# A decoder kernel with three lanes: score maxima carried into the stacks in two halves, own buffers for the third and fourth decay matrix, and a new instruction order with 288 unread products

## Chip, cores and metric

The kernel runs on one core of one Trainium2 chip. The metric is device time in microseconds; lower is better. Its engines are TensorE (PE in the profile, PEld for its weight loads), VectorE (DVE), ScalarE (ACT), GpSimd (POOL) and SyncE (SP), which here issues every transfer.

## The reference

32 sequences of 128 tokens by 128 features go through two decoder layers. Each sublayer's output is normalised (layer norm) after its residual is added.

```python
# layer 0
x = norm(mamba(x))            # x + out_proj(y * silu(z)), state space scan over 128 steps, 4 heads
x = norm(x + cross(x, ctx))   # one head, masked keys
x = norm(x + choice(x))       # 8 experts, each takes its 32 best tokens of a sequence, hidden 512
# layer 1
x = norm(x + linear(x))       # linear attention, 16 heads of 8
x = norm(x + heads(x, ctx))   # cross attention, 16 heads of 8, softmax over 128 keys
x = norm(x + mixture(x))      # 6 experts, 2 per token, hidden 256
```

The scan is computed in closed form: for each sequence and head a 128 by 128 matrix of decays, exp of sums of log decays between two steps, multiplied into the Gram matrix of C and B.

## The kernel before

**Tiles and lanes.** The 32 sequences are eight tiles of four (512 columns). A tile runs through 110 steps on TensorE, 84 on VectorE, 86 on ScalarE, 19 on GpSimd and 12 on SyncE. Tile n uses the buffers of lane n % 3 and is the lane's pass n // 3. So tiles 0, 3, 6 follow one another in lane 0, tiles 1, 4, 7 in lane 1, and 2, 5 in lane 2. A tile's input is loaded when its predecessor in the lane has made its last attention values (`load_next`), and its first normalisation waits until the predecessor's output rows are made.

**The order.** The order of each engine's steps over all tiles is written out in `TURNS`, a string per engine. Each digit is a turn: the next step of that tile, in the order of the list given to `run`. In TensorE's string `h` and `m` are unread products: `filler` multiplies constants into bank 2 or 3 and nobody reads the result. There are 252 of them (132 h, 120 m). Everything is in order on each engine: a step that waits holds up what stands behind it.

**Banks.** Every lane has two PSUM banks of its own (0 and 1); bank 2 (`bank_heads`) and bank 3 (`bank_mamba`) are shared by the lanes.

**The decay matrices.** For each of the four sequences GpSimd (`m_rd(b)`, L1665) multiplies a triangle by the log decays of 4 heads, TensorE (`m_seg(b)`, L566) sums them with a product, ScalarE (`m_l(b)`, L1490) takes Exp, VectorE (`m_mix(b)`, L1123) multiplies by the Gram matrix, TensorE (`m_yb(b)`, L579) applies it. `m_rd` writes one of two buffers, `PT[b % 2]`, so `m_rd(2)` waits for `m_seg(0)` and `m_rd(3)` for `m_seg(1)`.

**The heads attention.** Queries and keys are split into three bf16 parts each and stacked through DRAM into `QS` and `KS` (48 rows per head, two sets of stacks for all lanes). `x_max(n)` on TensorE (L810), n = 0 to 7, makes the scores of half a sequence's heads into two banks each, and 16 reductions on VectorE (`x_max(n)`, L954) take the negative maxima. Then comes the shift: TensorE transposes the maxima (`x_nmt`, L819), VectorE rounds them to bf16 and subtracts to get the rest (`x_shift`, L1318 and L1320), and SyncE carries both into rows 48 and 49 of the query stacks (`stack_shift`, L443). After that `x_weights(n)` (L836), n = 0 to 7, makes the shifted scores with 50 rows, `x_p` on ScalarE (L1560) takes Exp and `x_values` (L850) multiplies by the values. In the list `x_nmt` stands between `x_max(7)` and `x_weights(0)`:

```python
pe.wait_ge(counted["x_amax"][g], nth(i, g, "x_amax", 4 * GB - 1))      # x_nmt: all 16 maxima
pe.wait_ge(shift_in[number(i, g) % SETS], 32 * (number(i, g) // SETS) + 32)   # x_weights(0)
```

**Other lines named below.** L491 is every transpose of a tile (out of `R`: the tile's first step), L695 the up-projections of the choice experts (`f_up`, eight of them; tile 0 alternates between two banks, the others use one), L714 their down-projections, L726 the product that scatters them back (`f_add`), L634 the output projections, with `w_lout` that of the linear attention (`l_out`), L907 and L922 the up- and down-projections of the mixture's experts (`e_up`, ScalarE's Gelu at L1581; `e_down`). ScalarE's functions here are Exp, Tanh, Ln, a Gelu with the tanh approximation (choice, L1516) and Gelu (mixture), and a table load goes ahead of a function whose table isn't in place.

## Time and profile before

| | |
|---|---|
| median of 3 runs | 882.45 us (882.3 to 882.89) |
| the profiled execution's own time | 882.2 us |
| its span, first to last instruction | 880.4 us |
| TensorE busy | 810.1 us, 92% |
| TensorE weight loads | 557.8 us, 63% |
| VectorE busy | 603.3 us, 69% |
| ScalarE busy | 468.2 us, 53% |
| GpSimd busy | 286.7 us, 33% |
| mean granted TensorE clock | 0.995 |

Busy time is the time in which at least one instruction of the engine is recorded as running. TensorE's products are pipelined and their ends are modelled, so the records of two products overlap. "Waits" name who released an engine from idle time. The granted clock is a share of full speed.

### The profile page before, as it was taken

Reading aid. Unit: us, or ns where it says so; the run is one execution under the profiler, and the core shown is the slowest. Engines: PE = TensorE matmul, PEld = TensorE weight load, DVE = VectorE, ACT = ScalarE, POOL = GpSimd, SP = SyncE. Lnnn points to the kernel's source line nnn. Section 1 sums busy time; section 2 is a strip of 40 time slices with the busy share of each in tenths; the row PEclk is TensorE's granted clock in tenths of the full one; section 3 lists DMA queues with packets and bytes.
Section 4 is the critical chain, followed back from the end, with each engine's and each line's share of the span. In section 5 each row is a group of like instructions: output and inputs, shape, how many; then the busy total and the mean of one; then the engine's idle time right before and its main releaser. Section 6 shows DMA issues by size and latency. Waiting matters only on the chain.

```text
span 880.4 us, 20805 instructions
## 1 busy us (share of the span) xinstructions
PE 810.1 (92%) x8111; PEld 557.8 (63%) x8150; DVE 603.3 (69%) x1990; ACT 468.2 (53%) x863; POOL 286.7 (33%) x385
## 2 busy tenths in 40 slices
PE   5899999999999999999999999998999899899996
PEld 2457756866765657666775658666775567566645
DVE  4785598377677877587866777677679874557443
ACT  3463651654576534846366544865554545753732
POOL 2442452151416404452055402453416404310200
PEclk9999999999999999999999999999999999999998
DMA  8300022032102220024001320002301210320000
GB/s 313 123 1 14 24 66 57 16 73 65 45 4 74 44 66 3 2 76 118 1 16 44 67 73 1 16 13 73 96 15 50 68 44 4 74 72 1 27 1 13
DMA packets 23742, 42.89 MB, mean 49 GB/s; under 512 B 3150, under 2 KB 17116, under 8 KB 21852
## 3 DMA queue, kind: packets, MB, share of 16 engines
q1 hardware_dynamic: 23644, 41.55, 16.8%
q8 instruction: 65, 1.06, 0.5%
q14 instruction: 33, 0.27, 0.1%
HBM read 26.60 MB, written 14.68 MB: 47 GB/s over the span
## 4 chain that ended last, share of the span: by engine, by line
PE 35%; DVE 10%; ACT 7%; issue 2%; POOL 1%; POOLq 0%; DVEq 0%; ACTq 0%
PE bank L907 6%; PE bank L922 6%; PE bank L695 3%; PE bank L714 3%; PE bank L496 2%; PE bank L491 2%; PE bank L634 2%; ACT HF L1581 1%; PE bank_heads L850 1%; ACT L1581 1%; DVE st L961 1%; PE bank L679 1%; PE bank L566 1%; DVE R L1388 1%; POOL sm L1623 1%
## 5 line engine op out<-in xcount | busy, mean ns | idle before, releaser
L1623 POOL TENSOR_TENSOR sm<-sm,neg_half 128x4 f32<-128x4 f32 x56 | 59.2, 1058 | 368.0 <-DVE sm L975 355.8
L1581 ACT ACTIVATE HF<-bank,w_columns 128x512 f32<-128x512 f32 x90 | 61.3, 686 | 89.6 <-PE bank L907 89.4
L907 PE MATMUL bank<-T,w_we 128*128 128x512 f32 x180 | 97.2, 624 | 9.5 <-ACT HF L1581 9.5
L922 PEld LDWEIGHTS bank<-w_we,HF 128*128 128x128 f32 x720 | 85.5, 192 | 13.2 <-issue 12.0
L922 PE MATMUL bank<-w_we,HF 128*128 128x128 f32 x720 | 88.8, 277 | 0.4 <-DVE R L1388 0.4
L1665 POOL TENSOR_SCALAR PT<-w_shapes,sm 128x128 f32<-128x128 f32 x128 | 51.5, 426 | 90.0 <-DVE sm L1095 76.6
L1686 POOL TENSOR_SCALAR HF<-w_shapes,sm 128x128 f32<-128x128 f32 x64 | 50.0, 799 | 83.9 <-DVE sm L1224 83.9
L954 DVE TENSOR_REDUCE sm<-bank 128x4 f32<-128x512 f32 (+1 forms) x104 | 65.4, 644 | 14.6 <-PE bank_heads L810 3.9
L1388 DVE SCALAR_TENSOR_TENSOR R<-bank,sm,R 128x128 f32<-128x128 f32 x180 | 50.4, 340 | 33.6 <-PE bank L922 33.6
L695 PE MATMUL bank<-A,w_w 128*128 128x128 f32 x480 | 67.9, 284 | 5.5 <-ACT HF L1516 4.9
L695 PEld LDWEIGHTS bank<-A,w_w 128*128 128x128 f32 x480 | 58.7, 191 | 16.0 <-ACT HF L1516 9.6
L714 PE MATMUL bank<-w_w,HT 128*32 128x128 f32 x1024 | 60.0, 274 | 0.8 <-ACT HF L1516 0.8
L714 PE MATMUL bank<-w_w,HF 128*32 128x128 f32 x1024 | 60.0, 274 | 0.0
L714 PEld LDWEIGHTS bank<-w_w,HT 128*32 128x32 f32 x1024 | 54.4, 110 | 5.3 <-issue 3.6
L714 PEld LDWEIGHTS bank<-w_w,HF 128*32 128x32 f32 x1024 | 54.3, 110 | 0.0
L1450 ACT ACTIVATE X<-R,sm 128x128 f32<-128x128 f32 x48 | 23.6, 491 | 44.9 <-DVE sm L984 44.7
L1630 POOL TENSOR_SCALAR X<-R,mv,sm 128x128 f32<-128x128 f32 x48 | 40.9, 852 | 8.5 <-POOL sm L1623 7.0
L907 PEld LDWEIGHTS bank<-T,w_we 128*128 128x128 f32 x180 | 27.6, 192 | 22.8 <-ACT HF L1581 18.7
L1421 ACT ACTIVATE A<-bank 128x512 f32<-128x512 f32 (+1 forms) x40 | 23.8, 597 | 33.3 <-PE bank L491 13.5
L961 DVE BATCH_NORM_STATS2 st<-R 128x6 f32<-128x128 f32 x192 | 41.3, 276 | 0.0
L1560 ACT ACTIVATE PT<-bank 128x512 f32<-128x512 f32 x64 | 35.2, 595 | 7.7 <-PE bank L836 7.5
L1560 ACT ACTIVATE HT<-bank 128x512 f32<-128x512 f32 x64 | 34.9, 597 | 3.7 <-PE bank L836 3.6
(242 smaller groups left out, 1843.9 us busy)
## 6 DMA issues: line engine op xcount, KB each, us to landing
KS<-k_parts SPq DMA_DIRECT2D x16, 384.0 KB
w_w<-in_w_w SPq DMA_DIRECT2D x2, 2048.0 KB, 11.6
k_parts<-PT SPq DMA_DIRECT2D x16, 256.0 KB, 2.4
q_parts<-HT SPq DMA_DIRECT2D x8, 384.0 KB, 2.6
QS<-q_parts SPq DMA_DIRECT2D x16, 192.0 KB
A<-in_x SPq DMA_DIRECT2D x8, 256.0 KB, 3.6
CT<-in_ctxT SPq DMA_DIRECT2D x8, 256.0 KB
A<-in_ctx SPq DMA_DIRECT2D x8, 256.0 KB, 2.9
```

The costliest lines, as they stand in the source:

```text
L695: last = mm(bank[g][choice_bank(i, g, e)][:, f * P:(f + 1) * P], wt["w1"][:, e, f * P:(f + 1) * P], A[6 + e // 4][g][:, e % 4, :], start=T ...
L714: last = mm(bank[g][1][32 * q:32 * q + 32, b * P:(b + 1) * P], hid, wt["w2"][:, 4 * half + q, f, :], start=(f == 0), stop=(f == FT0 - 1), ...
L907: mm(bank[g][up_bank(i, g, n)][:], wt["we1"][:, e, f * P:(f + 1) * P], flat(T[g]), start=True, stop=True).then_inc(counted["e_up"][g], 1)
L922: last = mm(bank[g][down_bank(i, g, e)][:, b * P:(b + 1) * P], HF[e % 2][g][:, f, b * P:(b + 1) * P], wt["we2"][:, e, f, :], start=(f == 0 ...
L954: return dve.tensor_reduce(out_, in_, AX.X, op, negate=negate)
L961: last = dve.bn_stats(st6[g][:, b, :], src[:, b, :])
L1388: last = dve.scalar_tensor_tensor(R[g][:, b, :], bank[g][down_bank(i, g, e)][:, b * P:(b + 1) * P], sm[6][g][:, b * NE1 + e:b * NE1 + e + ...
L1560: act.activation(weights(g, n), bank[g][n % 2][:], ACT.Exp).then_inc(counted["x_p"][g], 1)
L1581: act.activation(HFW[g][:, 2 * (e % 2) + f, :], bank[g][up_bank(i, g, n)][:], ACT.Gelu, bias=col["b1"][:, n:n + 1]).then_inc(counted["e_ac ...
L1623: pool.tensor_tensor(sm[6][g][:, first:first + GB], sm[7][g][:, 0:GB], neg_half[:], ALU.pow)\
L1665: last = pool.tensor_scalar(PT[b % 2][g][:, h, :], tri, sm[5][g][:, b * HS + h:b * HS + h + 1], 0.0, ALU.mult, ALU.add)
L1686: last = pool.tensor_scalar(HFW[g][:, h, b * P:(b + 1) * P], tok_row, sm[0][g][:, n:n + 1], sm[0][g][:, 8 + n:9 + n], ALU.is_equal, ALU.mult)
```

## The change

The kernel computes the same. What differs:

- **Maxima in two halves.** The shift is made for the first two sequences of a tile (the first 8 reductions) and for the last two. `x_nmt(0)` stands behind `x_max(3)`, `x_shift(0)` behind the eighth reduction, `x_nmt(1)` behind `x_weights(0)`. `x_nmt(1)` uses bank 2. `x_max(4)` waits for the eighth reduction and `x_max(5)` also for the first shift. `x_weights(0)` waits for the first half's two transfers and for the 15th of the 16 reductions, `x_weights(4)` for the second half's two transfers; `x_values(0)` waits until the second half's shift has been read out of bank 2. From the ninth reduction on the three score banks rotate with an offset of one (`scores_bank`). There are 4 transfers per tile instead of 2, each half as large. The parts lie in another buffer (`HFW` instead of `HTW`).
- **Own decay buffers.** `m_rd(2)` and `m_rd(3)` write `A[6]` and `A[7]`; `m_rd` waits for the decays alone. `m_seg(3)` now stands ahead of `m_yb(1)` in TensorE's list.
- **A new order** for all five engines: TensorE has 888 turns of steps and 288 unread products (115 h, 173 m) instead of 880 and 252, VectorE 680 turns instead of 672, SyncE 104 instead of 96; ScalarE keeps 688 and GpSimd 152. Behind the last turn of tile 5 on TensorE there stood 41 turns and 45 unread products; now 125 turns and 91 unread products stand there. The last lines of TensorE's string are in the diff.

```diff
--- before.py
+++ after.py
@@ -117,42 +117,43 @@
 
 TURNS = {
...
-        "766775677mm77mm77mm77m77mm77m777mm7mm7mmmmmmmmmmmmmmmm7mm7m777hhhhhhh7hhhhh77777777777777777"
...
+        "mmmmmmmmmm66mm66mm666mmmm7676767m66677676767m67677777mm77mm77mm77677mm77m777mm7mm7mmmmmmmmmmmmmmmm7mm7m7"
+        "77hhhhhhh7hhhhh77777777777777777"
...
@@ -234,7 +235,7 @@
         q_out = {part: [stack.enter_context(nc.semaphore(f"q_out_{part}{g}")) for g in range(LANES)] for part in "hml"}
         k_out = [stack.enter_context(nc.semaphore(f"k_out{g}")) for g in range(LANES)]
         stack_in = [stack.enter_context(nc.semaphore(f"stack_in{n}")) for n in range(SETS)]
-        shift_in = [stack.enter_context(nc.semaphore(f"shift_in{n}")) for n in range(SETS)]
+        shift_in = [[stack.enter_context(nc.semaphore(f"shift_in{half}_{n}")) for n in range(SETS)] for half in range(2)]
         lane_free = [stack.enter_context(nc.semaphore(f"lane_free{g}")) for g in range(LANES)]
 
 
@@ -319,7 +320,7 @@
         MB = [PTW[g][0:1, 1, W // 2:W].bitcast(BF16) for g in range(LANES)]
         topv = lane("topv", [32, CAP])
         topi = lane("topi", [32, CAP], U32)
-        nmp = [[HTW[g][0:NH, n, 0:W // 2].bitcast(BF16) for g in range(LANES)] for n in range(2)]
+        nmp = [[HFW[g][0:NH, n, 0:W // 2].bitcast(BF16) for g in range(LANES)] for n in range(2)]
         bank_heads, bank_mamba = (stack.enter_context(nc.psum_tensor(name, [P, W], F32))
                                   for name in ("bank_heads", "bank_mamba"))
         bank = [[stack.enter_context(nc.psum_tensor(f"bank{g}{k}", [P, W], F32)) for k in range(2)]
@@ -344,9 +345,17 @@
 
             return QS[number(i, g) % SETS], KS[number(i, g) % SETS]
 
+        def scores_bank(n):
+
+            return (n + 1 + n // 8) % 3
+
         def weights(g, n):
 
             return (PTW, HTW)[n % 4 // 2][g][:, n % 2, :]
+
+        def decays(g, b):
+
+            return PT[b][g] if b < 2 else A[4 + b][g]
 
         def gate_rows(g, k, count):
 
@@ -437,11 +446,15 @@
                             .then_inc(stack_in[number(i, g) % SETS], 16)
                 return step
 
-            def stack_shift(i, g):
-                for n, part in enumerate("hl"):
-                    sp.wait_ge(*at(i, g, f"x_nm_{part}"))
-                    sp.dma_start(stacks(i, g)[0][KROWS + n:KROWS + n + 65:64], nmp[n][g])\
-                        .then_inc(shift_in[number(i, g) % SETS], 16)
+            def stack_shift(half):
+                cols = slice(2 * P * half, 2 * P * half + 2 * P)
+
+                def step(i, g):
+                    for n, part in enumerate("hl"):
+                        sp.wait_ge(*at(i, g, f"x_nm_{part}{half}"))
+                        sp.dma_start(stacks(i, g)[0][KROWS + n:KROWS + n + 65:64, :, cols], nmp[n][g][:, cols])\
+                            .then_inc(shift_in[half][number(i, g) % SETS], 16)
+                return step
 
             def store(i, g):
                 sp.wait_ge(*at(i, g, "n5_row1"))
@@ -462,7 +475,7 @@
                 load_weights(part)
             run(sp, "sp", [
                 load_ctx_rows, k_to_dram, stack_k, q_to_dram("h"), q_to_dram("m"), stack_q("h"), q_to_dram("l"),
-                stack_q("m"), stack_q("l"), stack_shift, load_next, store,
+                stack_q("m"), stack_q("l"), stack_shift(0), stack_shift(1), load_next, store,
             ])
             for g in range(LANES):
                 sp.wait_ge(lane_free[g], 16 * len(range(g, tiles, LANES)) + 16)
@@ -563,7 +576,7 @@
                     pe.wait_ge(counted["m_rd"][g], nth(i, g, "m_rd", b))
                     if b >= 2:
                         pe.wait_ge(counted["m_l"][g], nth(i, g, "m_l", b - 2))
-                    mm(bank[g][1 - b % 2][:], strict, PTW[g][:, b % 2, :],
+                    mm(bank[g][1 - b % 2][:], strict, flat(decays(g, b)),
                        start=True, stop=True).then_inc(counted["m_seg"][g], 1)
                 return step
 
@@ -801,32 +814,38 @@
                         if ahead(i, g):
                             pe.wait_ge(*at(*ahead(i, g), "x_sum3"))
                         last_read[2] = at(i, g, "x_sum3")
+                    if n == 5:
+                        pe.wait_ge(*at(i, g, "x_nm_l0"))
                     if n >= 1:
-                        pe.wait_ge(counted["x_amax"][g], nth(i, g, "x_amax", 2 * n - 2))
+                        pe.wait_ge(counted["x_amax"][g], nth(i, g, "x_amax", 2 * n - 1 if n == 4 else 2 * n - 2))
                     q_set, k_set = stacks(i, g)
                     for m in range(4):
                         for j in range(2):
                             rows = slice(64 * j, 64 * j + KROWS)
-                            last = mm(bank[g][(2 * n + j + 1) % 3][:, m * P:(m + 1) * P],
+                            last = mm(bank[g][scores_bank(2 * n + j)][:, m * P:(m + 1) * P],
                                       q_set[rows, 4 * s + m, b * P:(b + 1) * P],
                                       k_set[rows, 4 * s + m, b * P:(b + 1) * P], start=True, stop=True)
                     last.then_inc(counted["x_a"][g], 1)
                 return step
 
-            def x_nmt(i, g):
-                pe.wait_ge(counted["x_amax"][g], nth(i, g, "x_amax", 4 * GB - 1))
-                for b in range(GB):
-                    last = tr(bank[g][0][0:NH, b * P:(b + 1) * P], sm[0][g][:, b * NH:(b + 1) * NH], ident)
-                last.then_inc(sig("x_nmt", g), 1)
+            def x_nmt(half):
+
+                def step(i, g):
+                    pe.wait_ge(counted["x_amax"][g], nth(i, g, "x_amax", 8 * half + 7))
+                    for b in range(2 * half, 2 * half + 2):
+                        last = tr(bank[g][2 * half][0:NH, b * P:(b + 1) * P], sm[0][g][:, b * NH:(b + 1) * NH], ident)
+                    last.then_inc(sig(f"x_nmt{half}", g), 1)
+                return step
 
             def x_weights(n):
 
                 b, s = n // 2, n % 2
 
                 def step(i, g):
+                    if n % 4 == 0:
+                        pe.wait_ge(shift_in[n // 4][number(i, g) % SETS], 32 * (number(i, g) // SETS) + 32)
                     if n == 0:
-                        pe.wait_ge(shift_in[number(i, g) % SETS], 32 * (number(i, g) // SETS) + 32)
-                        pe.wait_ge(*at(i, g, "x_nm_l"))
+                        pe.wait_ge(counted["x_amax"][g], nth(i, g, "x_amax", 4 * GB - 2))
                     else:
                         pe.wait_ge(counted["x_p"][g], nth(i, g, "x_p", 2 * n - 1))
                     q_set, k_set = stacks(i, g)
@@ -842,6 +861,8 @@
                 b, s = n // 2, n % 2
 
                 def step(i, g):
+                    if n == 0:
+                        pe.wait_ge(*at(i, g, "x_nm_l1"))
                     if s == 0 and b:
                         pe.wait_ge(*at(i, g, f"x_sum{b - 1}"))
                     pe.wait_ge(counted["x_p"][g], nth(i, g, "x_p", 2 * n + 1))
@@ -926,11 +947,11 @@
 
             run(pe, "pe", [
                 m_xt, m_proj, m_xs1, m_bc, m_dtt, m_dt, m_gram, m_z0, m_rows, m_z1, m_seg(0), m_seg(1), m_yb(0),
-                m_seg(2), m_yb(1), m_seg(3), m_yb(2), m_yb(3), m_out, c_kt, c_xt, c_q, c_scores, c_pt, c_ot, c_out,
+                m_seg(2), m_seg(3), m_yb(1), m_yb(2), m_yb(3), m_out, c_kt, c_xt, c_q, c_scores, c_pt, c_ot, c_out,
...
-                x_max(3), x_max(4), x_max(5), x_max(6), x_max(7), x_nmt, x_weights(0), x_weights(1), x_values(0), x_weights(2), x_values(1),
+                x_max(3), x_nmt(0), x_max(4), x_max(5), x_max(6), x_max(7), x_weights(0), x_nmt(1), x_weights(1), x_values(0), x_weights(2), x_values(1),
...
@@ -1308,17 +1329,21 @@
                     dve.wait_ge(counted["x_a"][g], nth(i, g, "x_a", n // 2))
                     b, s, j = n // 4, n % 4 // 2, n % 2
                     first = NH * b + 8 * j + 4 * s
-                    rsum(sm[0][g][:, first:first + 4], seqs(bank[g][(n + 1) % 3][:]), ALU.max, negate=True)\
+                    rsum(sm[0][g][:, first:first + 4], seqs(bank[g][scores_bank(n)][:]), ALU.max, negate=True)\
                         .then_inc(counted["x_amax"][g], 1)
                 return step
 
-            def x_shift(i, g):
-
-                dve.wait_ge(*at(i, g, "x_nmt"))
-                dve.tensor_copy(nmp[0][g][:], bank[g][0][0:NH, :]).then_inc(sig("x_nm_h", g), 1)
-                dve.wait_ge(*at(i, g, "x_nm_h"))
-                dve.tensor_tensor(nmp[1][g][:], bank[g][0][0:NH, :], nmp[0][g][:], ALU.subtract)\
-                   .then_inc(sig("x_nm_l", g), 1)
+            def x_shift(half):
+                cols = slice(2 * P * half, 2 * P * half + 2 * P)
+
+                def step(i, g):
+                    rows = bank[g][2 * half][0:NH, cols]
+                    dve.wait_ge(*at(i, g, f"x_nmt{half}"))
+                    dve.tensor_copy(nmp[0][g][:, cols], rows).then_inc(sig(f"x_nm_h{half}", g), 1)
+                    dve.wait_ge(*at(i, g, f"x_nm_h{half}"))
+                    dve.tensor_tensor(nmp[1][g][:, cols], rows, nmp[0][g][:, cols], ALU.subtract)\
+                       .then_inc(sig(f"x_nm_l{half}", g), 1)
+                return step
 
             def x_div(half):
                 def step(i, g):
@@ -1401,8 +1426,8 @@
...
-                x_qparts, x_max(0), x_max(1), x_max(2), x_max(3), x_max(4), x_max(5), x_max(6), x_max(7), x_max(8),
-                x_max(9), x_max(10), x_max(11), x_max(12), x_max(13), x_max(14), x_max(15), x_shift, x_div(0),
+                x_qparts, x_max(0), x_max(1), x_max(2), x_max(3), x_max(4), x_max(5), x_max(6), x_max(7), x_shift(0), x_max(8),
+                x_max(9), x_max(10), x_max(11), x_max(12), x_max(13), x_max(14), x_max(15), x_shift(1), x_div(0),
...
             ])
@@ -1656,13 +1681,10 @@
             def m_rd(b):
 
                 def step(i, g):
-                    if b < 2:
-                        pool.wait_ge(*at(i, g, "m_decay"))
-                    else:
-                        pool.wait_ge(counted["m_seg"][g], nth(i, g, "m_seg", b - 2))
+                    pool.wait_ge(*at(i, g, "m_decay"))
                     apart(pool)
                     for h in range(HS):
-                        last = pool.tensor_scalar(PT[b % 2][g][:, h, :], tri,
+                        last = pool.tensor_scalar(decays(g, b)[:, h, :], tri,
                                                   sm[5][g][:, b * HS + h:b * HS + h + 1], 0.0, ALU.mult, ALU.add)
                     last.then_inc(counted["m_rd"][g], 1)
                 return step
```

## Rows read from the trace of the kernel before

**Rows 1.** Busy us (and instructions) of each engine in four windows, granted clock, DMA.

```profile
core 0: us, PE busy (x) PEld busy (x) DVE busy (x) ACT busy (x) POOL busy (x), PEclk, DMA share, GB/s
345.00:446.00 101.00, 95.85 (x1002) 67.67 (x997) 74.23 (x250) 57.21 (x107) 29.48 (x40) 1.00 0.16 43
...
547.00:648.00 101.00, 94.46 (x981) 67.59 (x973) 71.59 (x243) 61.28 (x112) 42.24 (x55) 1.00 0.17 46
...
749.00:823.00 74.00, 69.54 (x556) 46.89 (x548) 45.89 (x135) 41.65 (x68) 10.53 (x11) 0.98 0.17 44
823.00:881.00 58.00, 46.39 (x386) 29.41 (x390) 22.75 (x100) 21.37 (x39) 8.86 (x9) 0.95 0.04 15
```

**Rows 2.** Chain that ended last, in time: start us, us, what; landmarks of tiles 3 to 7.

```profile
536.72 1.92 PE bank L922 x16
...
637.07 2.02 PE bank L922 x16
639.09 0.91 PE bank L695 x8
...
721.55 0.97 PE bank L695 x8
```

**Rows 3.** Timeline around tile 7's shift (start us, us, instruction), and L443's transfers.

```profile
810.75 1.29 DVE L954 TENSOR_REDUCE sm<-bank 128x4 f32<-128x512 f32 x2
...
812.46 0.60 PE L819 MATMUL bank<-w_shapes,sm 128*16 128x128 f32 x4
...
813.10 0.68 DVE L1318 CAST HT<-bank 16x512 bf16<-16x512 f32 x1 [1.06 <-PE bank L819]
813.80 1.21 SPq L443 DMA_DIRECT2D QS<-HT  x2
813.81 0.68 DVE L1320 TENSOR_TENSOR HT<-bank,HT 16x512 bf16<-16x512 f32 x1
...
817.42 0.40 PE L836 MATMUL bank<-QS,KS 50*128 50x128 bf16 x8
...
L443 SPq DMA_DIRECT2D QS<-HT x16: 495/506/641, 161.0 to 814.5; - x16
```

**Rows 4.** Timeline of TensorE at landmarks of tile 0, then of tile 7.

```profile
79.75 0.72 PE L695 MATMUL bank<-A,w_w 128*128 128x128 f32 x5
...
95.53 0.72 PE L726 MATMUL bank<-A,HF 128*128 128x128 f32 x5
...
119.64 1.04 PE L634 MATMUL bank<-w_lout,A 128*128 128x128 f32 x7
...
143.60 0.23 PE L810 MATMUL bank<-KS,QS 48*128 48x128 bf16 x1
...
159.62 0.60 PE L819 MATMUL bank<-w_shapes,sm 128*16 128x128 f32 x4
...
740.73 2.02 PE L726 MATMUL bank<-A,HF 128*128 128x128 f32 x16 [0.47 <-ACT A L1539]
...
769.52 1.16 PE L634 MATMUL bank<-w_lout,A 128*128 128x128 f32 x8 [0.39 <-ACT A L1421]
...
792.95 0.23 PE L810 MATMUL bank<-KS,QS 48*128 48x128 bf16 x1
```

**Rows 5.** Waits: engine, line, released by: us in total, times, longest us.

```profile
POOL PT L1665 <- PE bank L566: 13.3, 7, 3.9
```

**Rows 6.** ScalarE's table loads by line (first and last of 11), and its timeline at 819.

```profile
L1581 ACT ACT_TABLE_LOAD x17 | 21.8, 1283 | 0.3
...
L1572 ACT ACT_TABLE_LOAD x1 | 1.3, 1283 | 0.0
...
818.97 1.28 ACT L1581 ACT_TABLE_LOAD   x1
820.26 0.69 ACT L1581 ACTIVATE HF<-bank,w_columns 128x512 f32<-128x512 f32 x1
```

**Rows 7.** Timeline of TensorE: a run of unread products.

```profile
22.33 3.40 PE L483 MATMUL bank_heads<-w_shapes 128*128 128x512 bf16 x15
```

More of the change, by code:

```diff
@@ L103 @@
     "linear_dve": "l_kmin l_kf l_qmin l_qf l_kvm0 l_zm0 l_kvm1 l_zm1 l_den l_rec l_att",
[L104 to L105 removed]
+    "heads_pe": "x_v0 x_v1 x_xt x_q x_nmt0 x_nmt1 x_rows0 x_rows1 x_at x_out0 x_out1",
+    "heads_dve": "x_v_sb x_q_r1 x_q_m x_q_l x_nm_h0 x_nm_l0 x_nm_h1 x_nm_l1"
                  + " x_rden0 x_att0 x_rden1 x_att1",
@@ L130 @@
-        "766775677mm77mm77mm77m77mm77m777mm7mm7mmmmmmmmmmmmmmmm7mm7m777hhhhhhh7hhhhh77777777777777777"
+        "0mmmmmmm000hh0h00hh02hh20hhhhhhhhhhhhhhhhh000hh0000hhh0hh010m0111010hhh01110hh0hh01hhhhhhhhhhh10hh0h01h0"
+        "1111hhhhhhhhhhh0hhhhhh01000110000000010020011212010222121010hhhhhhhhhhhh0101h120hh02102hhhhh220hh021hhhh"
+        "hh1hhhh2112h21212010101102100120102010100210001002m00200100100mmmm000110202m21mm10mm010012mmmm100mm01010"
+        "00mm0002mm0002010120210101120212m12223123332311233221332211133113311313113121133111312133mm32213121132m3"
@@ new lines @@
+        "1321211231313212111mmmmmm3111mm1131231233212313223mm3233243244434223444342322334442224224244322322442222"
+        "42324mmmmmm43342324223mm43424233223242424m224m2mm22232243243234423342434m3444354555453345554433454355335"
+        "3533535335343355333534355mm54345343345mmm53543433453535434333mmmmmm5333mm3353454354543445354545554656665"
+        "64566554466545446664466464644645644654464465546465mmmm546454456mm65445445464646m446m4mm44454465465465645"
+        "564656m56665767776755776767565556755775575575775567755557567567mmmm76657565567mmm75765655675756756555mmm"
@@ new lines @@
+        "22221200200000000000002002021112212001100120120101112022102202012111011112011100110331111333133333332233"
+        "23333311331312122321331233231222132133333133122322231222112221424222224444442444444433344443224422433233"
+        "42443234343423244424442433423334433323332233253353355555553555445554555533553534344543553455435445434355"
+        "55535543454454444344433444364644666666466665566566666666544554465456645545666455466466664556645556555645"
+        "55445554775557777777757777766767775577575656676577567765766675657777577765676665766666655566666667777777"
@@ new lines @@
+        "11123333121131131213133122121311111313333143433444344342244223423342442222242322432232222234442422432242"
+        "23324342424222222424444254545455455453355433544335533353343335533333433455553433533534353553443435333335"
+        "53555365655665666546446566455446644466544644444454454666546644456445445465466464444446466664766776777677"
+        "65757556575555767755555755755566556776775655755765575775665657555557577777757776676676667676766766666766"
+        "6667676767666666666666667777777777777777777776777777777777777777"
```

37 lines of the change are left out of this document (8 added, 29 removed).

## The prediction

> **What bounds the kernel now.** I read four views, in this order. First the engines' busy time in stretches [rows 1]. The eight tiles run in three lanes, so three are in flight through the middle. There, in windows of 101 us, TensorE is busy for 94.5 to 95.9 us, VectorE for 71 to 74, ScalarE for 57 to 61 and GpSimd for 29 to 42. The reader is to see an almost full TensorE whose busy time is still an upper bound: each record carries a tail that overlaps the next. Late in the run it is different: 69.5 of 74 us, and 46.4 of the last 58.
>
> Second the chain, for one landmark per tile [rows 2]. The last expert block of tile 3 starts at 536.72 and that of tile 4 at 637.07: one tile leaves every 100.4 us. A lane takes its next tile only when the old one has left, so the period is a third of what a tile with its hand-over takes. It falls if a tile's own way through gets shorter, as far as TensorE's free time allows.
>
> Third the timeline around one tile's score maxima, and fourth the waits of GpSimd and the table loads of ScalarE; both are read below.
>
> The span is 880.4 us, the profiled execution's own time 882.2 and the median of the timed runs 882.45. I sum against the span; 1.8 us lie around it, and the median is 0.25 above the execution's own time.
>
> **Part 1: the maxima.** In tile 7 the last reductions run from 810.75 to 812.04; then come the transposes at 812.46, a cast, a subtraction, two transfers issued from 813.80 on, and the first weight product at 817.42 [rows 3]. So 5.4 us pass between the last maximum and the first weight product; in tile 0 the transposes start at 159.62 [rows 4] and the picture is the same. The change carries the first half up while the second half's scores are made, and lets the first weight product start when the two banks it writes have been reduced. Four weight steps stand ahead of the first reader of the second half. Removed: 5.4 us, of which some 0.8 stays (one semaphore and the start of a product, estimated from the 0.42 us between 812.04 and 812.46, taken twice). That is 4.6.
>
> Added: in the middle of the maxima TensorE must wait for all eight reductions of the first half, then transpose; VectorE waits for the transposes (1.06 us) and makes two operations on 256 columns instead of 512 (0.34 to 0.68 us each, by the 0.68 of the whole ones) before its ninth reduction. This costs 1.06 + 2 x 0.34 = 1.7 us if nothing is overlapped, and nothing if another tile's products or reductions are in between; I take 1.5, since VectorE's list puts it directly between the eighth and the ninth. Net 3.1 us per tile; the bounds are 0 and 5.4. The reductions of other tiles queued behind that wait on VectorE lose the same 1.7 at most.
>
> The shift's transfers double from 16 to 32 issues of 506 ns [rows 3]: 8.1 us more on SyncE's queue over the whole run. They are hidden, as that queue spends most of its time waiting; what is queued behind them is the next tile's key parts or the store. If that cover were gone, a tile would start its maxima 1.0 us later. A half transfer won't be shorter than a whole one; it need only land inside four maxima steps (4 x 2.3 us, below) or four weight steps. [...]
>
> **Part 2: the decay matrices.** The third and fourth no longer wait for the first two to be read. GpSimd waited 13.3 us for that in 7 places [rows 5], 1.9 us each. I take 1.9 per tile for the way through the tile; the bounds are 0 (VectorE's multiplications are the slower link there) and 3.9, the longest. The fourth segment product now stands ahead of the second state product; it is ready earlier, so it costs nothing beyond its own 1 us.
>
> **Part 3: the table loads.** They follow from ScalarE's order. Grouping Exp with Tanh, Ln alone, and each Gelu alone but with Tanh beside it, I count 61 loads in the old order, and line by line these are those of the trace, 17 at L1581 down to 1 at L1572 [rows 6]. The new order has 54 by the same count: 7 x 1.283 = 9.0 us less of ScalarE. From the logarithm of tile 7 on there are 10 instead of 13, so 3 of the 7 fall where few tiles hide them. Half on the path: 1.9 us late, 2.6 us earlier; the bounds are nothing and all, 3.8 and 5.1. In the trace 1.28 us after a load begins the next function starts: 818.97, then 820.26 [rows 6]. The Trainium skill (ScalarE: Activation LUTs, What ACT_TABLE_LOAD costs) adds a drain and says 2.66 us for a switch; by that estimate the two terms would be 4.0 and 5.3 instead of 1.9 and 2.6. The trace shows no such drain, so the row decides.
>
> **Part 4: the unread products.** They go from 252 to 288. Fifteen in a row take 3.40 us [rows 7], 0.22 each, so 36 more are 7.8 us if each delays something. In the new order 91 stand behind tile 5's last turn instead of 45, where two tiles are left and TensorE would wait. I cost them at nothing, hidden in those waits; the bound is 7.8.
>
> **Part 5: the new order.** This is the largest part. Before, tile 5 is held back: of TensorE's turns 41 follow its last one, and tile 7 overtakes it. After, 125 follow (49 of tile 6, 76 of tile 7): tile 5 keeps the even rhythm, and at its end tile 7 stands at its third up-projection, just as tile 6 did when tile 4 ended. So I put the old rhythm forward: that step started at 639.09 for tile 6 [rows 2], and 100.4 later is 739.5 for tile 7, where it was 721.55 before. From there to the end the old kernel took 880.4 - 721.55 = 158.9. Sum with nothing gained: 898.4, 18 us more than before.
>
> Against this stands that tile 7 shares with one tile instead of two from there on. The comparison is tile 0 [rows 4]. From the scatter product to the linear attention's output product tile 7 took 769.52 - 740.73 = 28.8 us, tile 0 24.1 (119.64 - 95.53): 4.7 us. From the first score step to the transposes 812.46 - 792.95 = 19.5 against 16.0: 3.5. From the third up-projection to the scatter product 740.73 - 721.55 = 19.2 against 95.53 - 79.75 = 15.8, though tile 0 alone has a second bank there, so between 0 and 3.4. Together 8.2 to 11.6; I take 9.9.
>
> The head gains a little: when tile 0 ends, tile 1 stands at its fifth maxima step instead of its second. Three steps at 16.0/7 = 2.3 us are 6.9; these are other tiles' turns moved back in part, and I take 3.0.
>
> **The sum.** 898.4 - 9.9 (one rival less) - 3.1 (gap, tile 7) - 1.9 (tables, late) - 3.0 (head) - 2.6 (tables, earlier) - 6.7 = 871.2. The last term is the rhythm: a tile shorter by 3.1 + 1.9 = 5.0 us shortens the period by a third of it, 1.7, four times from tile 1's end to tile 5's. The execution's own time is then 873.0, 9.2 below 882.2, and the median 873.3. I say 873.5.
>
> **The rivals.** *Rival 1, slower: the even rhythm is paid and not earned back.* In the middle TensorE is 95 of 101 us busy [rows 1]; if it is truly full there, gap and decays give nothing but in tile 7. The sum is 898.4 - 8.2 - 3.1 - 1.9 = 885.2, a median of 887.3. It decides as soon as less than 18.0 us come back of what the evenly placed tile 5 costs. For it: the 18.0 is read from two rows, the gains are shares. Against: the busy time contains overlapping tails, so that the true one is lower. Chance 0.2.
>
> *Rival 2, no change: the gap was hidden anyway.* The full sum without the rhythm and earlier tables, 871.2 + 9.3 = 880.5, a median of 882.6. For it: the gap of a tile in the middle is filled with two other tiles' products. Chance 0.1 for landing within 0.2%.
>
> *Rival 3, more gained.* Whole gaps (5.4 late, (5.4 + 1.9)/3 x 4 = 9.7 in the rhythm), all table loads (9.0), the whole head (6.9) and 11.6: 898.4 - 42.6 = 855.8. Chance 0.1; 863 is where I cut.
>
> *Rival 4, the clock.* The granted clock is 1.00 in the middle, 0.98 in the window from 749 and 0.95 at the end [rows 1], so at most some 2 us are to be gained at 749 by more unread products; if they delay instead, up to 7.8 are lost and the forecast ends at 881. This sits inside the range. The Trainium skill (TensorE: Matmul & The Clock Gate, The HAM clock gate) has the clock follow recent activity of the array, which agrees with these rows.
>
> **The numbers.** 0.2% is what a measurement can tell from no change here, 1.8 us. Forecast 0.6, rivals 1 to 3 0.2, 0.1, 0.1. Faster takes the forecast and rival 3: 0.7; same 0.1; slower 0.2. The likeliest case's own range is 866 to 880. The range for 8 in 10 goes from 863 to 885.5: part of rival 3, all of rival 2 and the nearer half of rival 1.
>
> **What would show it.** Right: 54 table loads; under 1.5 us between the last maximum but one and the first weight product, 1 to 2 us of VectorE's wait after the eighth reduction; no wait of GpSimd on segment products; tile 5's last expert block near 728, tile 7's third up-projection beside it, tile 7's way from there near 143. Wrong: a period still at 100, which is rival 1 or 2; or the unread products of the last 140 us ending after the inputs of the next real product were ready.

## The result: 3.7 us faster, less than half of the forecast

The changed kernel takes 878.7 us (878.11 to 879.63, 6 runs) against 882.41 (882.08 to 883.36, 6 runs): a ratio of 0.9958, interval 0.9945 to 0.9971. The forecast was 873.5. The direction was right; of the 9 us forecast 3.7 came. The profiled execution took 878.69, its span is 876.8.

The busy time in windows, first the four that answer to [rows 1] (here and below two answers of one view are joined with "..."), then the time of tile 7 from its third up-projection on:

```profile
345.00:446.00 101.00, 96.46 (x1001) 68.12 (x1003) 75.52 (x252) 57.98 (x108) 31.26 (x43) 1.00 0.16 43
...
547.00:648.00 101.00, 95.64 (x1004) 67.89 (x1007) 75.07 (x251) 57.54 (x108) 32.05 (x44) 1.00 0.16 43
749.00:823.00 74.00, 66.85 (x699) 41.91 (x696) 37.63 (x119) 35.72 (x67) 13.42 (x14) 1.00 0.18 48
823.00:877.00 54.00, 43.14 (x331) 27.64 (x333) 19.73 (x84) 18.61 (x33) 6.91 (x7) 0.97 0.03 11
...
733.27:876.80 143.53, 123.97 (x1276) 81.12 (x1287) 66.97 (x231) 59.86 (x107) 28.09 (x30) 0.99 0.11 29
```

TensorE's busy time in the middle went up by about 1 us in 101. The chain in order of time (start, us, what) has the last expert block of tiles 1, 2, 3, 4 and 5, against [rows 2]:

```profile
331.24 1.92 PE bank L943 x16
...
431.81 1.80 PE bank L943 x16
...
531.53 1.80 PE bank L943 x16
...
631.08 1.80 PE bank L943 x16
...
731.51 1.92 PE bank L943 x16
```

The rhythm is now (731.51 - 331.24) / 4 = 100.1 us. It was 100.4 between tiles 3 and 4, so it was shortened by 0.3 against the distance that the prediction carried forward; the kernel before had 302.6 us for the three periods from tile 1 to tile 4 (its tile 1's block starts at 334.46). Counted over four periods, 302.6 + 100.4 = 403.0 became 400.3. Of what both kernels have, the three periods from tile 1 to tile 4, 302.6 became 631.08 - 331.24 = 299.8.

The timeline of TensorE, VectorE and SyncE around tile 7's maxima, against [rows 3]:

```profile
807.75 0.38 PE L836 MATMUL bank<-w_shapes,sm 128*16 128x128 f32 x2
...
808.17 0.41 DVE L1342 CAST HF<-bank 16x256 bf16<-16x256 f32 x1
808.61 1.06 SPq L455 DMA_DIRECT2D QS<-HF  x2
808.61 0.41 DVE L1344 TENSOR_TENSOR HF<-bank,HF 16x256 bf16<-16x256 f32 x1
...
813.91 0.69 DVE L975 TENSOR_REDUCE sm<-bank 128x4 f32<-128x512 f32 x1
...
815.37 0.40 PE L855 MATMUL bank<-QS,KS 50*128 50x128 bf16 x8
...
815.55 0.68 DVE L975 TENSOR_REDUCE sm<-bank_heads 128x4 f32<-128x512 f32 x1
```

The first half's shift runs at 808, in the midst of the maxima. The 15th reduction ends at 814.60 and the first weight product starts at 815.37, 0.77 later, and before the 16th reduction starts. A half-sized operation of the shift takes 0.41 instead of 0.68. TensorE's waits at the first transposes (L836) are 0.6 us in all; VectorE waits there 3.8 us, in two tiles of eight.

The table loads of ScalarE by line (count, busy us, mean ns, idle before), against [rows 6]:

```profile
L1606 ACT ACT_TABLE_LOAD x14 | 18.0, 1283 | 0.2
L1585 ACT ACT_TABLE_LOAD x10 | 12.8, 1283 | 0.2
L1541 ACT ACT_TABLE_LOAD x9 | 11.5, 1283 | 0.2
L1501 ACT ACT_TABLE_LOAD x8 | 10.3, 1283 | 0.1
L1530 ACT ACT_TABLE_LOAD x5 | 6.4, 1283 | 0.1
L1506 ACT ACT_TABLE_LOAD x4 | 5.1, 1283 | 0.1
L1524 ACT ACT_TABLE_LOAD x2 | 2.6, 1283 | 0.0
L1468 ACT ACT_TABLE_LOAD x1 | 1.3, 1283 | 7.3 <-POOL sm L1648 7.3
L1559 ACT ACT_TABLE_LOAD x1 | 1.3, 1283 | 0.0
```

These are 54 in all, as counted from the order. Of GpSimd's waits ahead of the decay steps, [rows 5], only the one for the decay itself is left:

```profile
POOL PT L1687 <- DVE sm L1116: 59.6, 7, 14.1
```

### The profile page after: what moved, and what is told of

It reads as the page before. It is cut to its first block, busy times and chain, and to the rows that moved or that the text cites. A ratio compares the mean times of both kernels' runs of the same rounds, so it can differ in the third digit from the quotient of the medians.

```text
span 876.8 us, 20920 instructions
## 1 busy us (share of the span) xinstructions
PE 812.2 (93%) x8141; PEld 559.9 (64%) x8186; DVE 600.0 (68%) x2006; ACT 458.9 (52%) x856; POOL 283.6 (32%) x385
## 4 chain that ended last, share of the span: by engine, by line
PE 64%; DVE 16%; ACT 13%; issue 5%; POOL 1%; DMA 0%; DVEq 0%; POOLq 0%; ACTq 0%
PE bank L928 8%; PE bank L943 8%; PE bank L708 6%; PE bank L727 5%; PE bank L509 4%; PE bank L504 3%; PE bank L647 3%; PE bank_heads L871 3%; ACT HF L1606 2%; PE bank L579 2%; DVE st L982 2%; PE bank L855 2%; DVE A L1052 2%; PE bank_mamba L592 2%; PE bank L605 2%
## 5 line engine op out<-in xcount | busy, mean ns | idle before, releaser
L975 DVE TENSOR_REDUCE sm<-bank 128x4 f32<-128x512 f32 x96 | 59.8, 641 | 15.2 <-PE bank_heads L825 8.9
L708 PEld LDWEIGHTS bank<-A,w_w 128*128 128x128 f32 x480 | 58.6, 191 | 13.3 <-ACT HF L1541 6.2
L1446 ACT ACTIVATE A<-bank 128x512 f32<-128x512 f32 (+1 forms) x40 | 23.9, 598 | 40.1 <-PE bank L504 23.5
L1687 POOL TENSOR_SCALAR PT<-w_shapes,sm 128x128 f32<-128x128 f32 x64 | 22.4, 371 | 59.6 <-DVE sm L1116 59.6
L496 PE MATMUL bank_mamba<-w_shapes 128*128 128x512 bf16 x137 | 39.1, 392 | 1.9 <-issue 0.9
```

The costliest lines, as they stand in the source:

```text
L496: mm(bank[0][k][:], dense[:, 0:P], dense, start=True, stop=True)
L708: last = mm(bank[g][choice_bank(i, g, e)][:, f * P:(f + 1) * P], wt["w1"][:, e, f * P:(f + 1) * P], A[6 + e // 4][g][:, e % 4, :], start=T ...
L975: return dve.tensor_reduce(out_, in_, AX.X, op, negate=negate)
```

## The experiments

Each ratio is against runs of the kernel before on the same chip. In microseconds the changed kernel is at 0.9958 x 882.4 = 878.7.

**1. The early start taken back.** TensorE's list and one wait, as shown, and twelve places of VectorE's string, so that the second shift follows the last maximum. All else is as in the changed kernel.

```diff
-                x_max(3), x_nmt(0), x_max(4), ..., x_max(7), x_weights(0), x_nmt(1), x_weights(1),
+                x_max(3), x_nmt(0), x_max(4), ..., x_max(7), x_nmt(1), x_weights(0), x_weights(1),
                     if n == 0:
+                        pe.wait_ge(shift_in[1][number(i, g) % SETS], 32 * (number(i, g) // SETS) + 32)
```

> The changed kernel with the early start of the weights taken back: the list of TensorE has the second transposes ahead of the first weight product, and that product waits for both halves of the shift. The maxima are still carried in two halves and everything else, buffers and order, is as in the changed kernel (twelve places of VectorE's order string differ, so that the second shift follows the last maximum). Theory 1 (the rhythm follows a tile's way through): every tile gets 5.4 us longer, a third of that, 1.8, is added to each of four periods, and 5.4 at the end: 878.7 + 12.6 = 891. Theory 2 (in the middle the gap is covered by the other tiles' products, only the last tile pays): 878.7 + 4 to 6 = 883 to 885, with the distance between the last expert blocks of tiles 1 and 5 within 1 us of the 400.3 of the changed kernel.

Measured: 910.77 us, ratio 1.0326 (1.0311 to 1.034), so 32 us more than the changed kernel. Neither theory had this. TensorE's waits ahead of weight loads, first this kernel's (L856 is the weight products' line), then the changed kernel's (L855):

```profile
PEld bank L856 <- issue: 29.4, 41, 3.1
...
PEld bank L856 <- ACT PT L1586: 10.4, 12, 1.9
```

```profile
PEld bank L855 <- issue: 13.6, 42, 0.8
PEld bank L855 <- ACT PT L1585: 6.5, 10, 0.9
```

The waits at the weight products grew by 20 us. The mean granted clock of the profiled execution fell from 0.996 to 0.984; by that, as an estimate, up to 0.012 x 900 = 11 us more go to the clock. The last expert block of tile 1 starts at 337.99 and that of tile 5 at 753.68: 415.7 us apart instead of 400.3. Each tile's late first product holds up TensorE's whole list, and all three lanes with it.

The turns say why it is so dear. In the kernel before, 2 to 7 turns of other tiles stand between a tile's transposes and its first weight product in TensorE's string. Here none stand between the second transposes and that product in five of the eight tiles, and 1, 5 and 1 in the others. So the 32 us are the price of a shift with almost nothing to cover it, and not what the early start is worth: a new order with the late start and covering turns was not tried. From this came **theory 3**: the list of an in-order engine pays in full for each wait that the turns standing ahead of it don't cover, and gets nothing for the removal of one that was covered.

**2. The decay buffers alone, in the old order.**

```diff
-                    mm(bank[g][1 - b % 2][:], strict, PTW[g][:, b % 2, :],
+                    mm(bank[g][1 - b % 2][:], strict, flat(decays(g, b)),
-                m_seg(2), m_yb(1), m_seg(3), m_yb(2)
+                m_seg(2), m_seg(3), m_yb(1), m_yb(2)
-                        pool.wait_ge(counted["m_seg"][g], nth(i, g, "m_seg", b - 2))
```

GpSimd's string is changed too: the four decay steps of a tile stand behind each other.

> The kernel before with the own buffers for the third and fourth decay matrix alone (and the fourth segment product ahead of the second state product, which the buffers need; GpSimd's order has the four decay steps of a tile behind each other). Old order otherwise, 252 unread products. Theory 1: 1.9 us per tile, a third of it in each of the periods and all of it at the end: 882.4 - 1.9 - 4 x 0.6 = 878. Theory 2: nothing in the middle, as the other tiles' work stands between these steps, and 0 to 1.9 in the last tile: 880.5 to 882.5.

Measured: 884.06 us, ratio 1.0015 (1.0006 to 1.0024). The 13.3 us that GpSimd waited [rows 5] were covered; removing them in the old order gives nothing and costs a little. The rhythm did not move either: the last expert blocks of tiles 1 and 4 start at 336.15 and 638.70, 302.6 us apart as before, where theory 1 has 0.6 less for each period.

**3. The halves alone, in the old order.** The new turns are put in like this (positions of tile t in TensorE's string): one more turn directly behind `x_max(3)`; the old turn of the transposes becomes `x_weights(0)`, with `x_nmt(1)` behind it.

```diff
-  ... x_max(3), x_max(4), ..., x_max(7), x_nmt, ..., x_weights(0)
+  ... x_max(3), x_nmt(0), x_max(4), ..., x_max(7), x_weights(0), x_nmt(1), ...
```

> The kernel before with the maxima in two halves alone, in the old order: each tile's first transposes are put directly behind its fourth maxima step, the first shift behind the eighth reduction, the first weight product takes the turn of the old transposes and the second transposes stand behind it. Old decay buffers, 252 unread products. Theory 1: 3.1 us less per tile: 882.4 - 3.1 - 4 x 1.0 = 875.3. Theory 2: only the last tile gains, 3 to 5 us: 877.5 to 879.5; and if the drain in the middle of the maxima is dearer than I took it where two other tiles wait behind it, less than that or a loss.

Measured: 904.49 us, ratio 1.0255 (1.0241 to 1.0269). The view of waits shows why: the eight transposes of the first half (L835) now wait for the eighth reduction with nothing ahead of them.

```profile
PEld bank L835 <- DVE sm L974: 16.5, 8, 3.0
```

The profiled execution took 900.48 at a mean granted clock of 0.994, so 18 us go with these waits; the other five took 904.2 to 906.3 at 0.986 to 0.988.

**4. Both kernel changes in the old order, placed the same way.**

```diff
 TURNS = {  # the old order with the turns of experiment 3; m_rd(0) to m_rd(3) behind each other on GpSimd
```

> Both kernel changes (halves and own decay buffers) in the old order, put into it as in the two kernels with one of them; 252 unread products. It differs from the changed kernel by the order alone. Theory 1: 882.4 - 5.0 - 4 x 1.7 = 870.6, so the new order itself would have cost 8 us. Theory 2: the sum of the two single kernels, 877 to 880, so the new order is worth 0 to 2 us.

Measured: 902.71 us, ratio 1.0231 (1.0218 to 1.0245). Both theories are over 20 us too low. The waits at the first transposes are the 16.5 us of experiment 3 again.

**5. The halves in the old order, with covered turns.** The only difference to experiment 3 is where the two new turns stand.

```diff
-  x_max(3), x_nmt(0), [turns of other tiles], x_max(4)
+  x_max(3), [turns of other tiles], x_nmt(0), x_max(4)
-  (VectorE) x_max(7), x_shift(0), [turns of other tiles], x_max(8)
+  (VectorE) x_max(7), [turns of other tiles], x_shift(0), x_max(8)
```

> The old order with the maxima in two halves alone, as in the kernel of 904.5 us, with one difference: each tile's first transposes stand directly ahead of its own fifth maxima step, and the first shift directly ahead of its ninth reduction, so that the turns of other tiles that stood between those steps now cover the wait for the eighth reduction. Theory 3 (a list pays in full for each wait that no turns cover): the 16.5 us that TensorE waited at the transposes go, for the most part, and the time is 884 to 892. If instead the halves themselves cost (two more VectorE operations and the drain of three banks), it stays above 898.

Measured: 887.0 us, ratio 1.0054 (1.0041 to 1.0067): 17.7 us came back from two moved turns per tile. The wait at the transposes is down to a fifth:

```profile
PEld bank L835 <- DVE sm L974: 3.6, 4, 1.2
```

But the kernel is still slower than before although the gap is gone. Tile 7's timeline on TensorE and ScalarE shows where its 5 us went (the first line is TensorE's, the others are ScalarE's):

```profile
817.27 0.40 PE L854 MATMUL bank<-QS,KS 50*128 50x128 bf16 x8
...
817.38 1.27 ACT L1605 ACTIVATE HF<-bank,w_columns 128x512 f32<-128x512 f32 x2 [1.56 <-PE bank L927]
820.67 0.69 ACT L1605 ACTIVATE HF<-bank,w_columns 128x512 f32<-128x512 f32 x1 [2.03 <-PE bank L927]
821.38 1.28 ACT L1584 ACT_TABLE_LOAD   x1
822.67 1.08 ACT L1584 ACTIVATE PT<-bank 128x512 f32<-128x512 f32 x2
```

The first weight product is there at 817.27, but ScalarE's list has three Gelus of another tile ahead of its Exp, which starts at 822.67. In the kernel before, the product starts at 817.42 [rows 3] and the Exp at 817.86. In this tile, the gap closed on TensorE is given back on ScalarE, whose order wasn't written anew. What the other tiles lose in this way is not shown.

**6. Both changes in the old order, covered.** It differs from the changed kernel by the order alone.

```diff
 TURNS = {  # the old order with the turns of experiment 5; m_rd(0) to m_rd(3) behind each other on GpSimd
```

> The old order with both kernel changes, the maxima placed as in the kernel above and the four decay steps of a tile behind each other in GpSimd's order. Against the changed kernel it differs by the order alone. Theory 3: 882 to 892, since the decays alone moved the old order by +0.15%; the new order is then worth 4 to 13 us, and all of the change's gain is in the order that was made for it.

Measured: 888.38 us, ratio 1.0067 (1.0053 to 1.0082). So the new order is worth about 9.6 us (0.9958 against 1.0067) to this kernel, at this placement of the new turns. Less than half of that is rhythm. The last expert blocks of tiles 1 and 4 start at 340.07 and 644.08 here and at 331.24 and 631.08 in the changed kernel: of the 11.7 us between the two profiled spans (888.5 and 876.8), 8.8 lie ahead of tile 1's last block and 4.2 in the three periods behind it, and the rest of the run gives 1.3 back.

**7. The new order with the two decay buffers of before.**

```diff
-                    mm(bank[g][1 - b % 2][:], strict, flat(decays(g, b)),
+                    mm(bank[g][1 - b % 2][:], strict, PTW[g][:, b % 2, :],
+                        pool.wait_ge(counted["m_seg"][g], nth(i, g, "m_seg", b - 2))   # b >= 2
```

> The changed kernel with the two decay buffers of before: the third and fourth decay step wait for the first and second segment product again. Everything else, the order too, is as changed. By the prediction the buffers give 1.9 us per tile, 1.9 + 4 x 0.6 = 4.5 us: 883. By theory 3 the new order has put the third and fourth segment product where they are ready without the wait, so taking the buffers away uncovers it: up to 1.9 in each of eight tiles, 879 to 894, most likely 886.

Measured: 889.0 us, ratio 1.007 (1.0056 to 1.0084). The buffers that were worth nothing in the old order are worth 10 us in the new one (`m_seg(3)` stays ahead of `m_yb(1)` here, so it is not experiment 2 turned round in every detail). GpSimd's wait is back, and twice as long as in [rows 5]:

```profile
POOL PT L1690 <- PE bank L579: 26.6, 9, 4.7
```

But 26.6 us of waiting on GpSimd cost the run 10. Tile 1's last expert block starts at 339.25, 8.0 later than in the changed kernel, and tile 5's at 742.78: only 3.3 of the 11.3 us between the profiled spans (888.1 and 876.8) come in the four periods, though half of the waiting falls between 345 and 735.

**8. Without the unread products of the middle**, 65 between tile 3's first and tile 5's last turn; one line of the string as an example.

```diff
-        "3533535335343355333534355mm54345343345mmm53543433453535434333mmmmmm5333mm3353454354543445354545554656665"
+        "3533535335343355333534355543453433455354343345353543433353333353454354543445354545554656665"
```

The kernel's strings hold the same with other line breaks.

> The changed kernel without the 65 unread products between the first turn of tile 3 and the last turn of tile 5 on TensorE (14.0 us at 0.22 each). All the computation stays. If TensorE is full in the middle and these products are on its path, the time falls by 10 to 14 us. If they stand in waits that are there anyway (theory 3: an engine's list stops as a whole at each wait that the turns ahead of it don't cover, and the planner's fillers mark those waits), nothing changes, within 2 us, and the granted clock of the middle stays at 1.00.

Measured: 880.9 us, ratio 0.9975 (0.9964 to 0.9986), so 1.5 us slower than the changed kernel, where the two intervals still touch. The time didn't fall, so these 14 us stand in waits, all or nearly all. The clock did not stay as expected: from 242 to 345 and from 446 to 547 it was 0.98, where the changed kernel has 1.00, and its mean is 0.993 instead of 0.996.

```profile
242.00:345.00 103.00, 96.47 (x1034) 69.39 (x1023) 76.61 (x254) 59.84 (x112) 34.49 (x47) 0.98 0.15 40
```

**9. Without the unread products behind tile 5's last turn**, 91 of them; the last lines of the string.

```diff
-        "mmmmmmmmmm66mm66mm666mmmm7676767m66677676767m67677777mm77mm77mm77677mm77m777mm7mm7mmmmmmmmmmmmmmmm7mm7m7"
-        "77hhhhhhh7hhhhh77777777777777777"
+        "6666676767676667767676767677777777777677777777777777777777777777777777"
```

> The changed kernel without the 91 unread products behind tile 5's last turn (19.7 us). All the computation stays. If part of them is on the path of the last two tiles, which would be the missing gain, the time falls, by up to 19.7. If they stand in waits, the time stays, or it rises where the granted clock falls to its lower level behind waits: the 143.6 us from tile 7's third up-projection to the end would then take longer while the granted clock in them is below 1.00.

Measured: 888.5 us, ratio 1.0065 (1.0051 to 1.0079), 9.4 us slower than the changed kernel. The profiled execution was the fastest of five, 885.15 at a mean granted clock of 0.984; the others have 0.975 to 0.978. In it the window from tile 7's third up-projection to the end has the same real work in 150.3 us instead of 143.5, and a granted clock of 0.91 instead of 0.99:

```profile
733.00:883.30 150.30, 114.58 (x1206) 78.29 (x1204) 67.66 (x233) 59.98 (x107) 28.10 (x30) 0.91 0.10 28
```

**10. Tanh for both Gelus.** The experts' hidden values are other numbers, as the expectation says.

```diff
-                    act.activation(HID[e % 4][g], bank[g][choice_bank(i, g, e)][:], ACT.Gelu_apprx_tanh)\
+                    act.activation(HID[e % 4][g], bank[g][choice_bank(i, g, e)][:], ACT.Tanh)\
-                    act.activation(HFW[g][:, 2 * (e % 2) + f, :], bank[g][up_bank(i, g, n)][:], ACT.Gelu,
+                    act.activation(HFW[g][:, 2 * (e % 2) + f, :], bank[g][up_bank(i, g, n)][:], ACT.Tanh,
```

> The changed kernel with Tanh in the place of both Gelus; the hidden values of the experts are therefore other numbers, all instructions and their order stay. By the count of the order there are 17 + 1 table loads instead of 54 + 1: up to 47.5 us less of ScalarE. Theory of the prediction (half a load is on the path): 24 us less. Theory 2 (the middle is TensorE's): only the loads of the last two tiles count, 0 to 8 us less. Theory 3: a load counts where the turns between don't cover it; the order was made with the loads in it, so the covered ones give nothing: 3 to 12 us less.

Measured: 871.29 us, ratio 0.9877 (0.9861 to 0.9893): 7.1 us less than the changed kernel by the ratios. Its table loads:

```profile
L1501 ACT ACT_TABLE_LOAD x8 | 10.3, 1283 | 0.1
L1506 ACT ACT_TABLE_LOAD x4 | 5.1, 1283 | 0.1
L1585 ACT ACT_TABLE_LOAD x3 | 3.8, 1283 | 0.1
L1468 ACT ACT_TABLE_LOAD x1 | 1.3, 1283 | 7.0 <-POOL sm L1648 7.0
L1559 ACT ACT_TABLE_LOAD x1 | 1.3, 1283 | 0.0
```

17 loads instead of 54: 7.1 us for 37, 0.19 us each, a seventh of its 1.283.

**11. One Gelu for both expert stages** (an approximation of the mixture's).

```diff
-                    act.activation(..., bank[g][up_bank(i, g, n)][:], ACT.Gelu,
+                    act.activation(..., bank[g][up_bank(i, g, n)][:], ACT.Gelu_apprx_tanh,
```

> The changed kernel with the tanh form of Gelu for the mixture's experts too, so that both expert stages use one table; this is an approximation of the mixture's Gelu. By the count of the order 46 + 1 loads instead of 54 + 1. At the 0.21 us per load that the kernel with Tanh showed (8 us for 37 loads) it is 1.7 us faster, 877; at the half of a load that the prediction took, 5.1 us faster, 873.6.

Measured: 878.51 us, ratio 0.9954 (0.9941 to 0.9966), not to be told from the changed kernel's 0.9958. Eight loads fewer in an order written with them give nothing that can be measured.

**12. More unread products in the middle**, one for each fifth turn, 109 in all; where both shared banks are in use they follow as soon as one is free. The order from tile 3's first turn on:

```diff
-        "3123332311233221332211133113311313113121133111312133mm322131..."
+        "3123332311233221332211133113311313113121133111h3m1m2m1m3m3mm..."
```

> The changed kernel with 109 more unread products, one behind each fifth turn of a step between the first turn of tile 3 and the last of tile 5, into whichever of the two shared banks is free there (23.5 us of TensorE). All the computation stays. If TensorE is full in the middle, all 23.5 are added: 900 to 902. If it waits at many turns, only a part is: at a third of the turns free it is 894, at half 890.

Measured: 894.43 us, ratio 1.0127 (1.011 to 1.0143), 14.9 us more than the changed kernel. That is 63% of the 23.5 us that were added by the count; the rest must stand where TensorE was waiting anyway. The 23.5 goes by the distance of two such products in a row, 0.22; what one by itself costs was not measured, so the 63% is rough.

## Why the prediction came out too low, step by step

- **Part 1, the gap of a tile by itself: right.** 0.77 us remain where 0.8 was written. The price in the middle of the maxima, 1.5 us in each tile, depends on the place: TensorE's wait is 16.5 us in all where no turns cover it (experiment 3), 3.6 where some do (5), and 0.6 in the changed kernel, where VectorE waits 3.8.
- **Part 2, 1.9 us per tile from the decay buffers: wrong as a constant.** It is nothing in the old order (experiment 2) and 10 us in the new one (7), 8 of them before tile 1 ends.
- **Part 3, the loads: the number was right, 54, the price wrong.** "Half on the path" was written; experiments 10 and 11 showed a seventh at most, for loads taken out of an order that was made with them. At that price the 7 loads are 1.3 us instead of 4.5, an estimate.
- **Part 4, the unread products hidden: right**, as far as shown: without the 65 of the middle or the 91 late ones the run is no shorter (experiments 8 and 9), though the fallen clock may hide a few us of the late ones. They do more than cost nothing. Without the late ones the granted clock falls and the run is 9.4 us longer. Rival 4 had at most 2 us for the clock, but for the products that the change adds; the 9.4 are for all 91, of which 45 stood there before. The Trainium skill (TensorE: Matmul & The Clock Gate, The HAM clock gate) ties the clock to the array's recent activity; experiment 9 agrees, 0.91 without and 0.99 with them.
- **Part 5, the new order's shape: right as a whole.** Tile 7's third up-projection starts beside tile 5's end, at 733.27, and from there to the end it takes 143.5 us; the sum has 158.9 - 9.9 - 3.1 - 1.9 = 144.0. Tile 5's block starts at 731.5; the sum has 737.5 - 3.0 - 9.3 = 725.2 (the prediction's list of signs says 728, which doesn't follow from its own terms). The stretches of tile 7 against [rows 3] and [rows 4] are below. From the third up-projection to the scatter product nothing came of the 0 to 3.4 us (19.7 after 19.2). From there to the linear attention's output product 5.8 came for 4.7 (23.0 after 28.8), but the granted clock of that stretch also rose, from 0.94 to 1.00, and the two causes were not parted. The next one, to the first score step, was given nothing and lost 1.2 (22.2 after 23.4). From there to the first weight product 7.3 came for 3.5 + 3.1 (17.2 after 24.5), and behind it 1.6 for the 1.9 of the tables (61.4 after 63.0).

```profile
753.00 2.05 PE L739 MATMUL bank<-A,HF 128*128 128x128 f32 x16
...
776.02 1.16 PE L647 MATMUL bank<-w_lout,A 128*128 128x128 f32 x8 [0.26 <-ACT A L1446]
...
798.21 0.23 PE L825 MATMUL bank<-KS,QS 48*128 48x128 bf16 x1
```

- **The head: the number right, in part by luck.** It gave 334.46 - 331.24 = 3.2 where 3.0 was written. But with both kernel changes in the old order tile 1's last block came 5.6 us later than before, at 340.07 (experiment 6), so the new order gave 8.8 there and the prediction had neither.
- **The rhythm: the step that failed.** The sum lets the four periods from tile 1's to tile 5's end shrink by 6.7 us for the shorter way of a tile and by 2.6 for tables, together 9.3. They shrank by 403.0 - 400.3 = 2.7. These 6.6 us are the miss, less 0.2 of the head and 0.5 of the last part: with the measured head, rhythm and last part (158.9 - 143.5 = 15.4, where 14.9 was forecast) the sum is 898.4 - 3.2 - 2.7 - 15.4 = 877.1, and the span is 876.8.

The reason given for that term was that a lane takes its next tile when the old one has left, so a tile shorter by 5 us shortens the period by a third of that. What the runs showed in its place is that a tile in the middle doesn't have a way of its own. Its steps stand in five fixed lists, between two other tiles' steps. A wait that was covered by those (the shift's 5.4 us, the decays' 1.9, most table loads) gives nothing when it goes, as experiments 2, 5 and 11 showed; the next step's turn comes when it comes. With the decay buffers alone the three periods from tile 1 to tile 4 took 302.6 us, as before, and with both changes in the old order 304.0. A wait of TensorE that isn't covered cost all lanes at least its own length (16.5 us of waits and 18 of time in experiment 3, 20 and 31 in 1, with the clock's share in the 31); a wait of GpSimd, which has slack, cost less than its length (26.6 and 10 in 7).

What the removal of waits gave is that a new order could be written which puts the steps closer, and that order is worth 9.6 us against the old one with the new turns covered (6). That TensorE limits how much closer is argued and not shown: it is busy for 96 of 101 us in the middle, and of work added there 63% lengthened the run (12), so little room was left. So rival 1's premise, that TensorE is full in the middle, is true for the most part, and its outcome, slower, did not come, since the last two tiles returned what the sum says.

Open stays how much of the 100.1 us period is TensorE's own work and how much is waits that a still better order could cover. Experiment 12 bounds it from one side only, and roughly. Also open is why experiment 2 is 0.15% slower rather than equal: its segment step and GpSimd's order were changed together with the buffers, and the three were not tried apart. The new order with neither kernel change, and the early start taken back with turns that cover the shift, were not run. No run here beat the changed kernel with the reference's computation; experiment 10 is faster, with another function in it.

## What to carry to other kernels

With engine orders written out by hand or by a planner, don't price a removed wait by its length. Look at which turns stand between the producer and the waiting step: if they cover it, the removal is worth nothing until all engines' orders are written anew, and what it is worth then must be measured. Price a wait that is added or uncovered on the fullest engine in full, once for each time that the list meets it, for everything behind it; on an engine with slack that is an upper bound. And don't judge such a kernel change and its order apart: both kernel changes were slower in the old order, and the new order was slower without the buffers and without the early start.

## What the runs showed of the hardware

Unread products are not only filling. Taking out 91 of them (19.7 us of TensorE's time) made the run 9.4 us longer, and the granted clock of the last 150 us fell from 0.99 to 0.91. Taking out 65 in the busy middle made it 1.5 us longer, at the edge of what could be told, and the clock there fell to 0.98 in two of four windows.

A table load is 1.283 us on ScalarE at every line of these traces, and the next function starts directly behind it (load at 821.38, Exp at 822.67 in experiment 5). Taken out of an order that was written with the loads in it, one saves the run 0.19 us or less.
